# A first prologue whose rows are transposed by TensorE in place of DMA, on eight cores of a Trainium2 chip

## Chip, cores, metric

The kernel runs on the 8 cores of one Trainium2 chip (two dies, cores 0 to 3 and 4 to 7). Each core computes two of the sixteen sequences by itself; no data goes between cores. The metric is the device time in microseconds of the slowest core, lower is better.

## The reference

One pre-norm transformer layer over x of 16 sequences x 2048 tokens x 1024 (float32). h = layernorm(x), without weights. Then attention with 16 heads of 64 channels and a further 32 channels of rotary position (RoPE) per head:

```python
q_c = heads(h @ Wq); q_r = rope(heads(h @ Wqr))
latent = h @ Wkvd                       # 1024 -> 256
k_c = heads(latent @ Wku); v = heads(latent @ Wvu)
k_r = rope(h @ Wkr)                     # one for all heads
scores = causal(concat(q_c, q_r) @ concat(k_c, k_r).T / sqrt(96))
x = x + (softmax with exp(lobo_log) added to its denominator)(scores) @ v @ Wo
x = x + bitlinear_ffn(layernorm(x))     # 1024 -> 4096 -> 1024, ternary weights, 8-bit activations
```

The change lies wholly in the first three lines, for the first of a core's two sequences.

## The kernel before, in words

A core's program is a chain of blocks, one behind the other with a barrier between them: constants; the prologue of sequence 0; the attention of sequence 0; the prologue and the attention of sequence 1; the feed-forward part with the output projection. Each engine has its own instruction stream and they meet at semaphores only.

`stage_prologue(0)` is the part in question. It takes the 2048 tokens in NST = 16 row blocks of 128 and in four groups c of 512 tokens (four row blocks).

- SP issues the loads of the row blocks into `xb` (four buffers), one more each time that a block is normalised, and the DMA transposes of `hb` (two buffers) into `hT3`, where the hidden state stands with its 1024 channels on partitions. It issues the weights between them too: `wkvd`, `wkr2`, `wvu`, `wqp` (the first head pair), the tables `tabk` and `tabq`, `wku`. All go through SP's one queue, in that order.
- VectorE does `stats(i)` (two bn_stats and a bn_aggr) and `hidden(i)` (reciprocal, then (x - mean) * rs into `hb[i % 2]`), one block apart, and between them `rope(c)` (three products and sums and three copies of the rotary part of the keys) and `projected_q(c)`, which multiplies the two projected Q halves of a group by a table. These two stand behind blocks 10 and 14 for groups 0 and 1, and behind all blocks for 2 and 3.
- ScalarE does `root(i)` (the square root of the variance), seven blocks ahead of what else it does, and copies results out of PSUM: the latent (`a_lat`), V (two halves a block), and the keys (`key`).
- TensorE does, for each group c: the latent (16 matmuls of 512 columns, L503), kr (8, L515), and for each of the group's four row blocks n: V (4, L550), for n = 2 the keys (2, L216), and half a Q projection (4, L209). Group c waits for the transposes of its four row blocks.
- POOL clears rows 96 to 127 of the four key tiles `KT`, sets rows 96 to 98 to one, casts the weights to bf16 and moves the projected Q into `QT` (`q_evict`).

`S` is the whole PSUM, 8 banks of 512 float32 columns: latent in banks 0 and 1, keys 2, kr 3, V 4 and 5, the two Q halves in 6 and 7.

Of the kernel before, what the change touches and what calls it, by code (L numbers as in the profile page):

```python
# [21 lines left out]
E = 1024  # L22
H, DH, DR, DKV = 16, 64, 32, 256
INNER = 4096
NST = 16
# [29 lines left out]
def build_program():  # L55
# [82 lines left out]
    with nc.Block() as blk:  # L138
# [14 lines left out]
        def _(vector):  # L153
# [22 lines left out]
          for b in range(2)]  # L176
# [8 lines left out]
                                sem("a_std"), sem("a_h"))  # L185
    a_hT = sems("a_hT", 2)
    a_w_in, a_w = sems("a_w_in", 6), sem("a_w_bf16")
# [72 lines left out]
    def stage_prologue(s):  # L260
# [4 lines left out]
        if s == 0:  # L265
            xb = [sb("xb%d" % b, [128, E], F32, sc) for b in range(4)]
            hb = [sb("hb%d" % b, [128, E], BF16, sc) for b in range(2)]
# [6 lines left out]
        P0 = NPAIR * s  # L274
        with nc.Block() as blk:
            @blk.sync
            def _(sync):
# [5 lines left out]

                def load_w(b, name, buf):
                    sync.dma_start(
                        out=buf[:].rearrange("p (k n) -> p k n",
                                             n=d[name].shape[1]),
                        in_=d[name].rearrange("(k p) n -> p k n",
                                              p=128)).then_inc(a_w_in[b], 16)

                def load_tabk():
                    sync.dma_start(
                        out=tabk[64:128, :],
                        in_=d["c_tabk"][64:128, :]).then_inc(a_w_in[5], 16)

                if s == 1:
                    load_tabk()
                    return
                for i in range(4):
                    load_x(i)  # L300
                load_w(0, "wkvd", w32[0])
                for i in range(NST):
                    sync.wait_ge(a_h, i + 1)
                    need(sync, a_hT[i % 2], 16 * (i // 2))
                    sync.dma_start_transpose(
                        out=hT3[:, :, 128 * i:128 * i + 128],
                        in_=hb[i % 2][:]).then_inc(a_hT[i % 2], 16)
                    if i + 4 < NST:
                        load_x(i + 4)
                    if i == 0:  # L310
                        load_w(1, "wkr2", wr32)
                        load_w(2, "wvu", w32[1])
                    if i == 1:
                        load_wq(sync, 0)
                        load_tabk()
# [45 lines left out]
            def _(vector):  # L361
# [13 lines left out]
                def hidden(i):  # L375
# [34 lines left out]

                def projected_q(c):
                    if s == 0 and c == 0:
                        vector.wait_ge(a_tab, 16)
                    for m in (2 * c, 2 * c + 1):
                        q_times_table(
                            vector,
                            S[:, 3072 + 512 * (m % 2):3584 + 512 * (m % 2)],
                            8 * P0 + m, c)

                if s == 0:  # L420
                    vown.count(vector.memset(V3[:, :, DH:DH + 1], 1.0))
                    stats(0)
                    for i in range(1, NST):
                        stats(i)
                        hidden(i - 1)
                        if i in (10, 14):
                            rope((i - 10) // 4)
                            projected_q((i - 10) // 4)
                    hidden(NST - 1)
                for c in range(2 if s == 0 else 0, 4):  # L430
                    rope(c)
                    projected_q(c)
                if s == 1:
# [15 lines left out]
            def _(scalar):  # L449
# [6 lines left out]
                def key(m):  # L456
# [3 lines left out]
                    k_evict(scalar, 2, P0, hd, c)  # L460

                if s == 0:
                    scalar.wait_ge(vown.s, 1)
                    for i in range(7):
                        root(i)
                for c in range(4):
# [5 lines left out]
                    for n in range(4):  # L472
                        i = 4 * c + n
                        if s == 0 and i + 7 < NST:
                            root(i + 7)
                        for f in range(2):
# [8 lines left out]
                        if n == 2:  # L485
                            key(2 * c)
                    key(2 * c + 1)

            @blk.tensor
            def _(tensor):  # L490
                for c in range(4):
                    g = 4 * s + c
                    if s == 0:
                        for b in range(2):
                            tensor.wait_ge(a_hT[b], 16 * (2 * c + 2))
                    else:
# [25 lines left out]
                    def query(m, k0):  # L522
                        if k0 == 0:
                            tensor.wait_ge(wq_bf, P0 + 1)
                            need(tensor, q_tm, 8 * P0 + m - 1)
                        for k in range(k0, k0 + 4):
                            mm = q_matmul(
                                tensor, S[:, 3072 + 512 * (m % 2):
                                          3584 + 512 * (m % 2)],
                                P0, m % 2, c, k)  # L530
# [12 lines left out]
                    for n in range(4):  # L543
# [939 lines left out]
```

## Time and profile before

| | |
|---|---|
| median of 3 runs | 2755.83 us (2755.2 to 2988.3) |
| the profiled execution | 2766.86 us |
| its span, slowest core (4) | 2765.2 us |
| spans of the 8 cores | 2744.0 to 2765.2 us |
| TensorE busy over the span | 93% |
| VectorE, ScalarE, GpSimd busy | 64%, 45%, 22% |

The busy shares are means over stages with different limits; the prologue is the first 109 us of the span. Times in the rows below are microseconds from the start of the span of core 4, unless marked ns. A matmul's time in the profile has its way through the array in it: of back-to-back matmuls of 512 columns the next starts 0.216 us after the last at full clock, while a single one is shown with 0.38 us.

### The profile page before, as it was taken

The page shows a single profiled execution, that of the slowest core. Times are in us where ns is not written, and L with a number is a line of the kernel's source. Part 1 is how long each engine was busy: PE and PEld are TensorE (multiplying, and loading weights), DVE is VectorE, ACT ScalarE, POOL GpSimd, SP SyncE. Part 2 cuts the span into 40 slices and gives each one's busy share as a digit, 9 for nine tenths or more (in the row PEclk, how much of TensorE's full clock was granted, in tenths as well). Part 3 has the DMA queues.
Part 4 walks back from the last instruction along what each step waited for, and adds up shares of the span by engine and source line. Part 5 has one row for each costly group of instructions (what it writes and reads, how often), then busy time and mean ns, then how long its engine had stood idle before and what let it go on. Part 6 is the DMA issues. An engine that isn't in the chain of part 4 may idle for free.

```text
span 2765.2 us, 55862 instructions; the slowest of 8 cores (2744.0 to 2765.2 us)
## 1 busy us (share of the span) xinstructions
PE 2562.3 (93%) x16578; PEld 1282.4 (46%) x16578; DVE 1772.3 (64%) x3264; ACT 1235.1 (45%) x2026; POOL 610.6 (22%) x1060
## 2 busy tenths in 40 slices
PE   3899899898899999985999999999999999999997
PEld 1355555554455555552444444444444444444443
DVE  5798898884688888882655556455555555554642
ACT  2589888886588888883111111111111111111110
POOL 3444444431466666540000000000000000000000
PEclk9899999999899999998999999999999999999987
DMA  9456456464354554465223222222223232232321
GB/s 243 124 162 177 131 165 179 129 169 81 102 145 140 144 142 141 132 200 172 57 51 68 61 55 61 54 62 54 65 50 69 48 71 52 68 62 54 62 50 31
DMA packets 395807, 282.18 MB, mean 102 GB/s; under 512 B 312064, under 2 KB 353152, under 8 KB 394624
## 3 DMA queue, kind: packets, MB, share of 16 engines
q1 hardware_dynamic: 395520, 278.60, 39.5%
q8 instruction: 150, 2.46, 0.4%
q14 instruction: 137, 1.12, 0.1%
HBM read 175.78 MB, written 44.04 MB: 79 GB/s over the span
## 4 chain that ended last, share of the span: by engine, by line
PE 53%; DMA 1%; DVE 0%; issue 0%; ACT 0%; DVEq 0%; SPq 0%; ACTq 0%
PE psD L1289 16%; PE psG L1271 16%; PE psU L1271 16%; PE psO L1248 4%; DMA gqT<-gupq 0%; DMA xqT<-xq 0%; DMA aT<-a_scr 0%; DVE h L1356 0%; DVE xq L1367 0%; DVE fst L1326 0%; DVE osb L1417 0%; ACT L1300 0%; DVE x L1322 0%; DVE gup L1377 0%; DVE mx L1380 0%
## 5 line engine op out<-in xcount | busy, mean ns | idle before, releaser
L927 DVE TENSOR_REDUCE nmx<-S 128x1 f32<-128x512 f32 (+3 forms) x1280 | 725.5, 605 | 83.2 <-PE S L823 34.9
L1019 ACT ACTIVATE PT<-S 128x512 bf16<-128x512 f32 (+1 forms) x1152 | 604.4, 577 | 109.7 <-PE S L843 63.0
L1312 ACT ACTIVATE gates<-psG,fg 128x1024 f32<-128x1024 f32 x128 | 142.6, 1114 | 1047.5 <-PE psG L1271 1047.1
L823 PE MATMUL S<-KT,QT 96*128 96x512 bf16 (+3 forms) x1280 | 452.6, 357 | 32.8 <-DVE nmx L927 21.8
L1271 PE MATMUL psG<-w8g,xqT 128*128 128x512 fp8e4 x2048 | 468.8, 382 | 14.7 <-DMA xqT<-xq 14.7
L1289 PE MATMUL psD<-w8d,gqT 128*128 128x512 fp8e4 x2048 | 457.6, 385 | 13.0 <-DMA gqT<-gupq 13.0
L1271 PE MATMUL psU<-w8u,xqT 128*128 128x512 fp8e4 x2048 | 466.6, 381 | 0.0
L843 PE MATMUL S<-QT,KT 128*128 128x512 bf16 (+3 forms) x1280 | 430.4, 347 | 37.5 <-ACT PT L1019 35.7
L1377 DVE TENSOR_TENSOR gup<-psU,gates 128x1024 f32<-128x1024 f32 x128 | 156.8, 1225 | 436.4 <-PE psU L1271 436.4
L209 PE MATMUL S<-w8g,w8u 128*128 128x512 bf16 x1024 | 346.6, 380 | 1.2 <-DVE qtmp L224 1.2
L882 PEld LDWEIGHTS S<-V,PT 128*128 128x128 bf16 x4352 | 248.9, 97 | 177.2 <-issue 45.2
L1289 PEld LDWEIGHTS psD<-w8d,gqT 128*128 128x128 bf16 x2048 | 202.7, 99 | 262.8 <-issue 43.8
L1271 PEld LDWEIGHTS psG<-w8g,xqT 128*128 128x128 bf16 x2048 | 201.6, 99 | 261.3 <-issue 29.3
L882 PE MATMUL S<-V,PT 128*128 128x65 bf16 x4352 | 296.6, 193 | 23.3 <-DVE oS L957 22.2
L1271 PEld LDWEIGHTS psU<-w8u,xqT 128*128 128x128 bf16 x2048 | 201.2, 98 | 244.3 <-issue 11.5
L843 PEld LDWEIGHTS S<-QT,KT 128*128 128x128 bf16 x1280 | 124.7, 97 | 115.8 <-issue 69.9
L823 PEld LDWEIGHTS S<-KT,QT 96*128 96x128 bf16 x1280 | 125.4, 98 | 92.2 <-issue 67.3
L239 POOL TENSOR_TENSOR QT<-qtmp,qswp 32x512 bf16<-32x512 f32 x128 | 161.5, 1261 | 19.2 <-POOL QT L237 5.7
L1380 DVE TENSOR_REDUCE mx<-gup 128x1 f32<-128x1024 f32 x128 | 156.2, 1220 | 13.9 <-DVE gup L1377 0.9
L1417 DVE SCALAR_TENSOR_TENSOR osb<-psD,fd,x 128x1024 f32<-128x1024 f32 x32 | 41.1, 1284 | 156.9 <-PE psD L1289 156.9
L234 POOL COPY qswp<-qtmp 32x512 f32<-32x512 f32 x128 | 78.1, 610 | 267.4 <-DVE qtmp L224 260.7
L209 PEld LDWEIGHTS S<-w8g,w8u 128*128 128x128 bf16 x1024 | 98.7, 97 | 82.4 <-issue 10.5
(102 smaller groups left out, 2395.6 us busy)
## 6 DMA issues: line engine op xcount, KB each, us to landing
wr<-wgT SPq DMA_DIRECT2D x64, 512.0 KB, 5.5
wr<-wuT SPq DMA_DIRECT2D x64, 512.0 KB, 4.8
wr<-wdT SPq DMA_DIRECT2D x64, 512.0 KB, 4.8
w8u<-wqp SPq DMA_DIRECT2D x16, 1024.0 KB, 8.3
fx<-x SPq DMA_DIRECT2D x32, 512.0 KB, 5.5
out<-osb SPq DMA_DIRECT2D x32, 512.0 KB, 6.2
w_scr<-w8o SPq DMA_DIRECT2D x96, 128.0 KB, 1.7
xb<-x SPq DMA_DIRECT2D x16, 512.0 KB, 6.1
```

The lines of the kernel that those rows point to most:

```text
L209: return tensor.matmul(out=ps, lhsT=wqb[P % 2][:, a:a + 128], rhs=hT[:, T * k + 512 * c:T * k + 512 * (c + 1)], start=(k == 0), stop=(k == 7))
L239: gpsimd.tensor_tensor(q[64:96, cols], tq[64:96, :], qswp[64:96, :], ALU.add).then_inc(q_ev, 1)
L823: mm = tensor.matmul(out=bank(n % 3, w), lhsT=QT[P % 2][hd][0:96, 128 * i:128 * i + 128], rhs=KT[P % 2][hd][0:96, 512 * c:512 * c + w], st ...
L843: mm = tensor.matmul(out=slot(r, c0, c0 + w), lhsT=KT[P % 2][hd][:, 128 * j:128 * j + 128], rhs=QT[P % 2][hd][:, 512 * Q + off: 512 * (Q + ...
L882: mm = tensor.matmul(out=S[:, 3584 + 65 * t:3584 + 65 * t + 65], lhsT=pt(p, Q, hd, j, t), rhs=V3[:, H * j + 2 * p + hd, 0:65], start=(j == ...
L927: vector.tensor_reduce(out=nmx[U % 2][:, a:a + 1], in_=bank(n % 3, w), axis=AX.X, op=ALU.max, negate=True).then_inc(m_max, 1)
L1019: scalar.activation(out=PT[:, a:a + w], in_=slot(r, 0, w), func=AF.Exp).then_inc(slot_free, 1)
L1271: mm = tensor.matmul(out=ps[:, 512 * n:512 * (n + 1)], lhsT=xqT[t % 2][:, 128 * k: 128 * k + 128], rhs=wsb[:, a:a + 512], start=(k == 0), ...
L1289: mm = tensor.matmul(out=psD[:, 512 * n:512 * (n + 1)], lhsT=gqT[:, 128 * k:128 * k + 128], rhs=w8d[:, a:a + 512], start=(k == 0), stop=(k ...
L1312: scalar.activation(out=gates[u % 2][:], in_=psG[:], func=AF.Silu, scale=fg[:, t:t + 1]).then_inc(f_gate, 1)
L1377: vector.tensor_tensor(gup[:, q4], psU[:], gates[u % 2][:], ALU.mult).then_inc(f_gup, 1)
L1380: vown.count(vector.tensor_reduce(out=mx[:, Q:Q + 1], in_=gup[:, q4], axis=AX.X, op=ALU.max, apply_absolute_value=True))
```

## The change

For the first prologue alone (s = 0):

- The DMA transposes go. TensorE transposes each row block in 8 steps of 128x128 (`transposed_tokens`) into bank 7, read as bf16, and ScalarE copies the bank to `hT3` (`tokens`). The first four blocks are done ahead of the groups, block i + 4 at the end of row block i's work.
- `hb` has four buffers. VectorE waits for the transposes of the block four back.
- Bank 7 is taken, so both Q halves use bank 6, one after the other, and each waits for VectorE's product of the one before it.
- The roots stand two blocks ahead of the copies, within `tokens(i)`, ahead of the copy.
- VectorE's order is another: `rope(c)` behind `hidden(4c + 4)`, the products of the Q halves behind `hidden(4c + 5)` and `hidden(4c + 7)`; only group 3 is left for the end.
- ScalarE issues `wkvd`, `wkr2`, `wvu`, `wqp` and `tabk`, on its own DMA queue. SP issues x, `wku` behind x block 5, `tabq` behind x block 6, and the second `wqp`.
- POOL sets rows 96 to 127 of each `KT` to one in a single memset, in place of two. (The Q rows 99 to 127 are zero, so the product is the same.)

Its core, without declarations:

```diff
                 for i in range(4):
                     load_x(i)
-                load_w(0, "wkvd", w32[0])
                 for i in range(NST):
-                    sync.wait_ge(a_h, i + 1)
-                    need(sync, a_hT[i % 2], 16 * (i // 2))
-                    sync.dma_start_transpose(
-                        out=hT3[:, :, 128 * i:128 * i + 128],
-                        in_=hb[i % 2][:]).then_inc(a_hT[i % 2], 16)
                     if i + 4 < NST:
+                        sync.wait_ge(a_h, i + 1)
                         load_x(i + 4)
-                    if i == 0:
-                        load_w(1, "wkr2", wr32)
-                        load_w(2, "wvu", w32[1])
                     if i == 1:
-                        load_wq(sync, 0)
-                        load_tabk()
+                        sync.wait_ge(a_w, 1)
+                        load_w(sync, 3, "wku", w32[0])
                     if i == 2:
-                        sync.wait_ge(a_w, 1)
-                        load_w(3, "wku", w32[0])
-                    if i == 3:
                         sync.dma_start(out=tabq[:],
                                        in_=d["c_tabq"]).then_inc(a_tab, 16)
...
                             gown.count(gpsimd.memset(KT[b][h][96:128, :],
-                                                     0.0))
-                            gown.settle(gpsimd)
-                            gown.count(gpsimd.memset(KT[b][h][96:99, :],
                                                      1.0))
...
-                    need(vector, a_hT[i % 2], 16 * (i // 2))
+                    need(vector, a_tp, i - 3)
                     vector.tensor_scalar(
-                        out=hb[i % 2][:], in0=xb[i % 4][:],
+                        out=hb[i % 4][:], in0=xb[i % 4][:],
...
                     stats(0)
-                    for i in range(1, NST):
-                        stats(i)
-                        hidden(i - 1)
-                        if i in (10, 14):
-                            rope((i - 10) // 4)
-                            projected_q((i - 10) // 4)
-                    hidden(NST - 1)
-                for c in range(2 if s == 0 else 0, 4):
+                    for i in range(NST):
+                        if i + 1 < NST:
+                            stats(i + 1)
+                        hidden(i)
+                        c = i // 4 - 1
+                        if c >= 0 and i % 4 == 0:
+                            rope(c)
+                        if c >= 0 and i % 4 == 1:
+                            projected_q(2 * c)
+                        if c >= 0 and i % 4 == 3:
+                            projected_q(2 * c + 1)
+                for c in range(3 if s == 0 else 0, 4):
                     rope(c)
-                    projected_q(c)
+                    projected_q(2 * c)
+                    projected_q(2 * c + 1)
...
+                def tokens(i):
+                    if i + 2 < NST:
+                        root(i + 2)
+                    scalar.wait_ge(a_tp, i + 1)
+                    scalar.copy(
+                        out=hT3[:, :, 128 * i:128 * i + 128],
+                        in_=S[:, 3584:4096].bitcast(BF16).rearrange(
+                            "p (k t) -> p k t", k=8)).then_inc(a_hT, 1)
+
                 if s == 0:
+                    load_w(scalar, 0, "wkvd", w32[0])
                     scalar.wait_ge(vown.s, 1)
-                    for i in range(7):
-                        root(i)
+                    root(0)
+                    load_w(scalar, 1, "wkr2", wr32)
+                    load_w(scalar, 2, "wvu", w32[1])
+                    root(1)
+                    load_wq(scalar, 0)
+                    load_tabk(scalar)
+                    for i in range(4):
+                        tokens(i)
...
                         if n == 2:
                             key(2 * c)
+                        if s == 0 and i + 4 < NST:
+                            tokens(i + 4)
                     key(2 * c + 1)
...
+                def transposed_tokens(i):
+                    tensor.wait_ge(a_h, i + 1)
+                    need(tensor, a_hT, i)
+                    for k in range(8):
+                        mm = tensor.transpose(
+                            S[:, 3584 + 64 * k:3648 + 64 * k].bitcast(BF16),
+                            hb[i % 4][:, 128 * k:128 * k + 128], c_ident[:])
+                    mm.then_inc(a_tp, 1)
+
+                if s == 0:
+                    for i in range(4):
+                        transposed_tokens(i)
                 for c in range(4):
                     if s == 0:
-                        for b in range(2):
-                            tensor.wait_ge(a_hT[b], 16 * (2 * c + 2))
+                        tensor.wait_ge(a_hT, 4 * c + 4)
...
-                            need(tensor, q_tm, 8 * P0 + m - 1)
+                            need(tensor, q_tm, 8 * P0 + m - s)
+                        b = 6 if s == 0 else 6 + m % 2
...
                         query(2 * c + n // 2, 4 * (n % 2))
+                        if s == 0 and i + 4 < NST:
+                            transposed_tokens(i + 4)
```

## Rows read from the trace of the kernel before

**Rows 1.** Spans and mean granted clock of the dies.

```profile
die 0 (median of its cores): 2747.2 us, clock 0.982
die 1 (median of its cores): 2761.0 us, clock 0.975
```

**Rows 2.** Windows of core 4: busy us of each engine, TensorE's granted clock, DMA share, GB/s.

```profile
8.00:18.00 10.00, 0.00 (x0) 0.00 (x0) 6.11 (x11) 1.87 (x3) 9.40 (x6) 1.00 0.97 279
76.00:80.00 4.00, 3.80 (x10) 1.29 (x11) 3.66 (x8) 2.86 (x7) 0.00 (x0) 0.59 0.87 219
80.00:92.00 12.00, 12.00 (x56) 5.28 (x55) 11.00 (x21) 5.64 (x11) 7.54 (x7) 1.00 0.35 68
46.00:61.00 15.00, 14.64 (x60) 6.19 (x61) 10.25 (x21) 5.62 (x13) 1.28 (x1) 1.00 1.08 306
61.00:79.00 18.00, 13.98 (x57) 5.25 (x56) 14.83 (x30) 8.00 (x18) 5.10 (x6) 0.94 1.10 241
...
92.00:105.00 13.00, 13.00 (x61) 5.68 (x59) 4.68 (x9) 6.62 (x12) 7.20 (x9) 1.00 0.00 0
```

**Rows 3.** TensorE's timeline: start, duration, line, matmuls, [idle time before and releaser].

```profile
46.36 5.09 PE L503 MATMUL S<-w8g,wosb 128*128 128x512 bf16 x16 [46.36 <-DMA w8g<-hb]
51.38 1.91 PE L515 MATMUL S<-w8g,wosb 128*64 128x512 bf16 x8
...
60.57 3.62 PE L503 MATMUL S<-w8g,wosb 128*128 128x512 bf16 x16
...
76.20 1.50 PE L550 MATMUL S<-wosb,w8u 128*128 128x512 bf16 x4 [2.34 <-ACT V L479]
77.50 1.91 PE L209 MATMUL S<-w8g,w8u 128*128 128x512 bf16 x4
79.21 4.06 PE L503 MATMUL S<-w8g,wosb 128*128 128x512 bf16 x16
...
92.39 3.62 PE L503 MATMUL S<-w8g,wosb 128*128 128x512 bf16 x16
...
104.27 1.03 PE L209 MATMUL S<-w8g,w8u 128*128 128x512 bf16 x4
109.77 0.26 PE L823 MATMUL S<-KT,QT 96*128 96x128 bf16 x1 [4.47 <-PEq L275]
```

**Rows 4.** VectorE's timeline: stats, hidden, rope, the products with the table.

```profile
11.15 1.29 DVE L365 BATCH_NORM_STATS2 bst<-xb 128x6 f32<-128x512 f32 x2 [3.12 <-DMA xb<-x]
...
32.59 0.81 DVE L381 TENSOR_SCALAR hb<-xb,mv,rs 128x1024 bf16<-128x1024 f32 x1 [6.72 <-DMA w8g<-hb]
...
52.44 1.29 DVE L365 BATCH_NORM_STATS2 bst<-xb 128x6 f32<-128x512 f32 x2 [0.50 <-DMA xb<-x]
...
55.12 1.29 DVE L365 BATCH_NORM_STATS2 bst<-xb 128x6 f32<-128x512 f32 x2
...
61.74 0.69 DVE L392 TENSOR_TENSOR kra<-S,tabk 32x512 f32<-32x512 f32 x1
...
64.77 1.29 DVE L224 TENSOR_TENSOR qtmp<-S,w8u 128x512 f32<-128x512 f32 x2
```

**Rows 5.** DMA: x loads and their median us to landing; the longest early issue on SP.

```profile
xb<-x SPq DMA_DIRECT2D x16, 512.0 KB, 6.1
...
20.36 5.02 SPq L305 DMA_TRANSPOSE w8g<-hb  x1
```

**Rows 6.** Groups by line and shape: busy us, mean ns, idle before.

```profile
L479 ACT CAST V<-S 128x512 bf16<-128x512 f32 x32 | 17.1, 585 | 7.8 <-PE S L550 7.8
...
L335 POOL MEMSET KT<- 3x2048 bf16 x4 | 7.6, 1894 | 0.5
...
L468 ACT CAST w8u<-S 128x1024 bf16<-128x1024 f32 x4 | 4.0, 1012 | 15.2 <-PE S L503 15.2
```

**Rows 7.** TensorE, four matmuls of 128x128 in a row, in the attention.

```profile
114.89 0.63 PE L895 MATMUL S<-sb_c_ident,msp 128*128 128x128 bf16 x4
...
604.41 0.39 PE L895 MATMUL S<-sb_c_ident,msp 128*128 128x128 bf16 x4
```

More of the change, by code:

```diff
@@ L185, in build_program @@
                                 sem("a_std"), sem("a_h"))
-    a_hT = sems("a_hT", 2)
+    a_tp, a_hT = sem("a_transposed"), sem("a_hT")
     a_w_in, a_w = sems("a_w_in", 6), sem("a_w_bf16")
@@ L266, in stage_prologue @@
             xb = [sb("xb%d" % b, [128, E], F32, sc) for b in range(4)]
-            hb = [sb("hb%d" % b, [128, E], BF16, sc) for b in range(2)]
+            hb = [sb("hb%d" % b, [128, E], BF16, sc) for b in range(4)]
             bst = sb("bst", [128, 2 * 12], F32, sc)
@@ L274, in stage_prologue, with load_w, load_tabk @@
         P0 = NPAIR * s
+        def load_w(eng, b, name, buf):
+            eng.dma_start(
+                out=buf[:].rearrange("p (k n) -> p k n",
+                                     n=d[name].shape[1]),
+                in_=d[name].rearrange("(k p) n -> p k n",
+                                      p=128)).then_inc(a_w_in[b], 16)
+        def load_tabk(eng):
+            eng.dma_start(
+                out=tabk[64:128, :],
+                in_=d["c_tabk"][64:128, :]).then_inc(a_w_in[5], 16)
         with nc.Block() as blk:
@@ L282, in load_x @@
                             a_x_in[i % 4], 16)
[L284 to L294, printed above, removed]
                 if s == 1:
-                    load_tabk()
+                    load_tabk(sync)
                     return
@@ L300, in _ @@
                     load_x(i)
-                load_w(0, "wkvd", w32[0])
                 for i in range(NST):
-                    sync.wait_ge(a_h, i + 1)
-                    need(sync, a_hT[i % 2], 16 * (i // 2))
-                    sync.dma_start_transpose(
-                        out=hT3[:, :, 128 * i:128 * i + 128],
-                        in_=hb[i % 2][:]).then_inc(a_hT[i % 2], 16)
                     if i + 4 < NST:
+                        sync.wait_ge(a_h, i + 1)
                         load_x(i + 4)
-                    if i == 0:
-                        load_w(1, "wkr2", wr32)
-                        load_w(2, "wvu", w32[1])
                     if i == 1:
-                        load_wq(sync, 0)
-                        load_tabk()
+                        sync.wait_ge(a_w, 1)
+                        load_w(sync, 3, "wku", w32[0])
                     if i == 2:
-                        sync.wait_ge(a_w, 1)
-                        load_w(3, "wku", w32[0])
-                    if i == 3:
                         sync.dma_start(out=tabq[:],
@@ L409, in rope, with projected_q @@
                             in_=KT[0][0][64:96, 512 * c:512 * (c + 1)]))
-                def projected_q(c):
-                    if s == 0 and c == 0:
+                def projected_q(m):
+                    if s == 0 and m == 0:
                         vector.wait_ge(a_tab, 16)
[L414 to L418, printed above, removed]
+                    b = 6 if s == 0 else 6 + m % 2
+                    q_times_table(vector, S[:, 512 * b:512 * (b + 1)],
+                                  8 * P0 + m, m // 2)
                 if s == 0:
@@ L473, in _ @@
                         i = 4 * c + n
-                        if s == 0 and i + 7 < NST:
-                            root(i + 7)
                         for f in range(2):
@@ L524, in query @@
                             tensor.wait_ge(wq_bf, P0 + 1)
-                            need(tensor, q_tm, 8 * P0 + m - 1)
+                            need(tensor, q_tm, 8 * P0 + m - s)
+                        b = 6 if s == 0 else 6 + m % 2
                         for k in range(k0, k0 + 4):
                             mm = q_matmul(
-                                tensor, S[:, 3072 + 512 * (m % 2):
-                                          3584 + 512 * (m % 2)],
+                                tensor, S[:, 512 * b:512 * (b + 1)],
                                 P0, m % 2, c, k)
```

## The prediction

> **What bounds the kernel now.** I read the spans of the cores first [rows 1]: die 1, with the slowest core, is 14 us behind die 0 at a slightly lower clock, so the cores of one run differ by more than the sum below. The windows [rows 2] and TensorE's timeline show a first prologue that ends with TensorE's last matmul at 105.3 us [rows 3]; after it comes 2655 us of attention and feed-forward that the diff doesn't touch. Of the waits one is large: TensorE's first matmul stands 46.4 us behind the DMA transposes of the first four row blocks [rows 3]. In its timeline [rows 3] the reader is to see four groups of 512 tokens beginning at 46.4, 60.6, 79.2 and 92.4 us: 14.2, 18.6, 13.2 and 12.9 us. The last is what TensorE needs alone (58 matmuls at 0.22 us each); the first holds a start at 1.2 GHz, the second waits of TensorE. So the prologue is 46 us of start, 52 us of work and 7 us of waits and slow clock, and the stages behind start when it ends: a microsecond here is a microsecond of the total, and no more than about 50 us could be had.
>
> In VectorE's timeline [rows 4] the 16-row-block pipeline is seen: a block takes 2.68 us where nothing waits (52.44 to 55.12), but the early ones wait for transposes (6.72 us ahead of the one at 32.59) and for x. DMA is full: in 8 to 18 us its share is 0.97 at 279 GB/s, in 61 to 79 us 1.10 [rows 2].
>
> **Part by part.** *Transposes leave DMA.* In 80 to 92 us nearly all DMA traffic is transposes, 68 GB/s at a share of 0.35 [rows 2], that is 194 GB/s at full share against 288 for loads in 8 to 18 us. Sixteen of 0.26 MB cost some 21 us of the DMA engines, and that goes. What remains is 15.7 MB: 8.4 of x, the rest weights and tables. At 279 GB/s that is 56 us, still more than VectorE needs to begin, so loads stay a limit until about 45 us. The Trainium skill (Advanced Engine Details and Errata, section X-Bar Transpose (TRN2)) says that transposes move as fast as ordinary transfers; by that only 15 us would be freed. The row disagrees, and the row decides; by the page the case for the change would be weaker still.
>
> *Weights issued by ScalarE.* They ran behind x on SP's queue; now wkvd (1 MB) competes with x blocks 0 to 3 (2 MB). No row shows two queues at once: either x is first as before (block 0 at 11.15 us [rows 4]) or it has half the rate and lands near 13 us. I take 13. ScalarE also issues wkr2, wvu, wq and tabk ahead of its roots. An issue is 0.4 to 0.8 us, but with much outstanding one took 5.02 us [rows 5]; behind it root(2) and VectorE's hidden(2) would stand. I take nothing for it, as SP's first five went through unhindered, and keep 0 to 5 us.
>
> *First latent matmul.* The row block 3 needs stats(4) before it in VectorE's order, so x block 4, asked for after hidden(0) (about 19 us) and 6.1 us under way [rows 5]: 25; stats and hidden 2.7: 27.7; its copy on ScalarE stands behind root(5), which needs stats(5) (1.6): 29.3; root 0.3, copy 1.0 [rows 6] and handovers: TensorE starts its first group at 31 to 32 us in place of 46.4. This is the gain, 14 us.
>
> *Where it goes.* In the new order rope(c) stands on VectorE ahead of stats(4c+6), and it needs kr of group c. So for group c+1 VectorE can't run ahead while TensorE computes group c, as it does now (blocks to 9 are done before rope(0) at 61.74 [rows 4]). And each copy out of the bank stands behind root(i+2), so behind stats(i+2). From rope(c) to the next latent: rope 3.03 (61.74 to 64.77), three pairs of stats and hidden 8.04, two products with the table 1.4, stats(4c+9) 1.6 [rows 4], root 0.3, copy 1.0 [rows 6], six handovers of 0.1: 16.0 us. With latent 3.55 and kr 1.9 ahead of it [rows 3], a group's period is 21.5 us; now it is 18.6 at its worst. For the last of the three, stats of blocks 16 and 17 don't exist: about 19.3.
>
> Rope(0) waits for kr(0), 32 plus 5.1 at 1.2 GHz plus 1.9 = 39, and for tabk, the last of ScalarE's loads. Ahead of tabk go x 0 to 5, ScalarE's 4.2 MB and, at half share, wku, x6 and some of tabq: near 9 MB, at 279 GB/s from 8.3 us on: 40. So rope(0) at 39.5, the second latent at 55.5, the third at 77.0, the fourth at 96.3, its end at 109.2 (12.9, as now) against 105.3: **+3.9 us**. The tail to the attention's first matmul (4.5 us [rows 3]) stays.
>
> *TensorE's additions.* 128 transposes: the rows nearest are groups of four 128x128 matmuls, 0.39 us at 2.4 GHz, 0.63 at 1.2 [rows 7], so 0.62 to 1.06 us per block, 10 to 17 us in all. They fill time in which TensorE waits for VectorE; were that cover gone, they would be 0.65 us a block on the path. A transposed read out of PSUM as bf16 has no row: between 0.59 (128x512) and 1.01 us (128x1024) [rows 6]; I take the latter, same element count. It adds 4 us a group to a ScalarE that is busy 6.6 of 13 us in 92 to 105 [rows 2]: room enough.
>
> *Single Q bank.* query(2c+1) waits for the product of 2c, 0.7 us, beside value and key matmuls (1.3 us): nothing. *Memsets:* four of 1.9 us [rows 6] go; POOL then waits for wkvd anyway (cast at about 18), which nothing yet needs: nothing. wku is now waited for on SP after x5: x6 stands behind it, it lands near 36, needed at about 42.
>
> *Clock.* At 76.2 us TensorE came back from a wait of 2.34 us and ran at 1.2 GHz: four matmuls 1.91 in place of 1.03, granted clock 0.59 in 76 to 80 us [rows 2, 3]. Ahead of each later latent the new order leaves about 2.5 us idle. A latent that starts slow costs 5.09 against 3.62, 1.5 us [rows 3]. Two such: 0 to 3; I take 1.5.
>
> Sum: -14 at the first latent, +18 in the groups, +1.5 clock: **+5.4 us**. The profiled execution took 2766.9 us (span 2765.2), 11 above the median of 2755.8; the sum is a difference within it, so it goes on the median: **2761.2 us**.
>
> **Rivals.** *A: TensorE stays fed.* If VectorE's order doesn't bind (copies and ropes find their inputs early), groups cost 12.9 plus 4 x 0.65 = 15.5: 32 + 1.5 + 3 x 15.5 + 12.9 = 93, 12 us earlier: 2743.5. For it: TensorE, not VectorE, has the most work in 92 to 105 us [rows 2]. Against: rope must wait for kr in program order, which no speed removes. *B: slower, by the clock.* TensorE is idle about a quarter of each group; if after each wait over 2 us it stays at 1.2 GHz, latent and kr take 10.9 at most in place of 5.5 and 7.5 at least, on the path three times: +2 to +5 each, and the last group +1.5: 2766 to 2772. It decides if the idle time ahead of a latent is over the 2.34 us seen. *C: ScalarE's issues block* for the 5.02 us once seen and roots come late: rope(0) at 43 to 44: 2765. *D: loads come faster without transposes*: at the 306 GB/s of 46 to 61 us [rows 2] tabk is there at 37.7 and rope(0) waits for kr at 39 or, with blocks 4 and 5 faster too, 37.7: 2 us earlier, 2759; it lies in my forecast's own range. The Trainium skill (DMA: Bandwidth & Descriptors, section Issuing engines are not separate DMA queues) says that a second issuing engine saves issue time only, since all share the same 16 DMA engines; by it D is worth only what the transposes free. No row here shows two queues.
>
> **How the numbers follow.** Forecast with D (2755 to 2766): 0.57. A: 0.15. B: 0.18. C: 0.10. The range cuts about a tenth on each side: 2746 to 2770. A measurement of this kernel can tell about 2% (55 us) from no change; the whole wait that the change attacks is 46 us, so all cases lie within: faster 0.01, same 0.97, slower 0.02 (a lower clock in the attention behind it, which no step here causes).
>
> **What the changed profile would show.** The first latent at 31 to 32 us; rope(0) idle ahead of it on DMA tabk or kr; the latents of L503 at 55, 77, 96; VectorE's idle time in the prologue released by kr, no longer by DMA w8g; copies waiting with their roots for stats. Wrong if the second latent comes before 50 or the period is under 18 us: then rope or root doesn't bind. If the attention's first matmul moves and the total doesn't, something behind absorbs it.

## The result: slower by 0.8%, outside the range

The changed kernel took 2775.97 us (median of four runs, 2775.4 to 2776.4). Against runs of the kernel before on the same chip the ratio is 1.0078, 95% interval 1.0063 to 1.0093: slower, by some 21.5 us. Every ratio here is of fast runs alone, since in some runs of most kernels the cores of one die or of both had a lower granted clock and took longer. I had predicted +5.4 us, 2761.2, with 2746 to 2770 as the range. The sign was right; the size was four times too small, and the time lies 6 us outside the range.

The profiled execution took 2776.4 us. The dies are level here, unlike before [rows 1]; so cores are compared by a mark inside the program, the attention's first matmul. Before it came at 104 to 114 us (mean of the eight cores 108.9), after at 125.4 to 129.1 (mean 127.7): 18.8 us of the 21.5 are lost in the first prologue.

```profile
die 0 (median of its cores): 2769.8 us, clock 0.979
die 1 (median of its cores): 2768.6 us, clock 0.981
```

TensorE's timeline of core 1, the slowest of the changed kernel (start, duration, line, operation, [idle time ahead and releaser]). The profile names a buffer by the tensor it lies in: `w8g` is the hidden state `hT3`, `wosb` the cast weights, `w8u` the latent, the Q weights and `tabq`. L501 are the transposes, L520 the latents of the four groups, L842 the attention's first matmul:

```profile
20.16 1.01 PE L501 MATMUL S<-sb_c_ident,hb 128*128 128x128 bf16 x8 [20.16 <-DVE hb L368]
...
34.36 1.01 PE L501 MATMUL S<-sb_c_ident,hb 128*128 128x128 bf16 x8 [4.88 <-ACT w8g L456]
36.95 6.12 PE L520 MATMUL S<-w8g,wosb 128*128 128x512 bf16 x16 [1.58 <-ACT w8g L456]
43.00 1.91 PE L532 MATMUL S<-w8g,wosb 128*64 128x512 bf16 x8
...
50.03 1.87 PE L209 MATMUL S<-w8g,w8u 128*128 128x512 bf16 x4 [4.15 <-POOL w8u L331]
...
54.25 1.75 PE L209 MATMUL S<-w8g,w8u 128*128 128x512 bf16 x4
...
66.74 4.89 PE L520 MATMUL S<-w8g,wosb 128*128 128x512 bf16 x16 [2.88 <-ACT w8g L456]
...
90.12 5.14 PE L520 MATMUL S<-w8g,wosb 128*128 128x512 bf16 x16 [3.11 <-ACT w8g L456]
...
111.69 3.61 PE L520 MATMUL S<-w8g,wosb 128*128 128x512 bf16 x16 [1.35 <-ACT w8g L456]
...
129.05 0.27 PE L842 MATMUL S<-KT,QT 96*128 96x128 bf16 x1 [4.46 <-PEq L288]
```

Beside [rows 3] the reader is to see this: the first latent is 9 us earlier (46.4 to 37.0), and the gain is gone at the second, which is 6 us later (60.6 to 66.7). Then each group adds its share: periods of 23.4 and 21.6 us in place of 18.6 and 13.2, and the later latents wait for ScalarE's copy (w8g) where they had waited for nothing, and run slower.

VectorE's timeline of the same core (L352 statistics, L368 hidden, L379 rope's first product, L388 its sum, L224 a product for Q):

```profile
11.64 1.29 DVE L352 BATCH_NORM_STATS2 bst<-xb 128x6 f32<-128x512 f32 x2 [3.46 <-DMA xb<-x]
...
31.33 1.29 DVE L352 BATCH_NORM_STATS2 bst<-xb 128x6 f32<-128x512 f32 x2 [4.98 <-DMA xb<-x]
...
49.07 0.69 DVE L379 TENSOR_TENSOR kra<-S,tabk 32x512 f32<-32x512 f32 x1 [12.20 <-DMA tabk<-c_tabk]
...
50.59 1.67 DVE L388 TENSOR_TENSOR KT<-kra,krb 32x512 bf16<-32x512 f32 x1
...
56.11 0.69 DVE L224 TENSOR_TENSOR qtmp<-S,w8u 128x512 f32<-128x512 f32 x1 [0.38 <-PE S L209]
...
58.53 1.78 DVE L368 TENSOR_SCALAR hb<-xb,mv,rs 128x1024 bf16<-128x1024 f32 x1 [0.18 <-DVE rs L364]
...
65.43 1.75 DVE L368 TENSOR_SCALAR hb<-xb,mv,rs 128x1024 bf16<-128x1024 f32 x1 [0.18 <-DVE rs L364]
73.58 0.69 DVE L379 TENSOR_TENSOR kra<-S,tabk 32x512 f32<-32x512 f32 x1 [6.40 <-PE S L532]
...
97.21 0.69 DVE L379 TENSOR_TENSOR kra<-S,tabk 32x512 f32<-32x512 f32 x1 [6.65 <-PE S L532]
```

Against [rows 4], VectorE stood idle for 12.2 us ahead of rope(0), until its table came (kr(0), the other thing it waits for, was done 4.2 us before that, at 44.9), and the next ropes 6.4 and 6.7 us waiting for kr. No statistics run in that time, though x is there for most of it (block 6 landed at 39.5): it is the program's order that stops VectorE. The next rows are of ScalarE's queue, ScalarE and GpSimd:

```profile
13.79 4.61 ACTq L277 DMA_DIRECT2D w<-wvu  x1
...
19.56 5.21 ACTq L284 DMA_DIRECT2D tabk<-c_tabk  x1
24.87 0.29 ACT L442 ACTIVATE sd<-mv,epsc 128x1 f32<-128x1 f32 x1 [5.45 <-DVE mv L357]
...
47.99 1.89 POOL L331 CAST w8u<-w8u 128x2048 bf16<-128x2048 f32 x1 [15.15 <-DMA w8u<-wqp]
...
58.50 1.26 POOL L239 TENSOR_TENSOR QT<-qtmp,qswp 32x512 bf16<-32x512 f32 x1 [0.15 <-POOL QT L237]
...
65.38 1.26 POOL L239 TENSOR_TENSOR QT<-qtmp,qswp 32x512 bf16<-32x512 f32 x1
```

And the DMA view by queue (packets, MB, share of the 16 engines; q1 is SP's queue, q10 ScalarE's), of 20 to 26 us and then of 32 to 38 us, and its issues (KB each, median us to landing), answering to [rows 5]:

```profile
q10 hardware_dynamic: 1161, 1.43, 73.8%
q1 hardware_dynamic: 122, 0.46, 20.9%
...
q1 hardware_dynamic: 349, 1.48, 79.8%
q10 hardware_dynamic: 301, 0.43, 24.6%
...
xb<-x SPq DMA_DIRECT2D x10, 512.0 KB, 10.9
...
w8u<-wqp ACTq DMA_DIRECT2D x1, 1024.0 KB, 28.7
...
tabk<-c_tabk ACTq DMA_DIRECT2D x1, 512.0 KB, 29.4
```

In 20 to 26 us ScalarE's queue, with wkr2, wvu, wq and tabk outstanding, got 76% of the bytes, and x block 4, asked for at 20.1, landed at 31.3. In 32 to 38 us it is the reverse: the two queues moved about as many packets each, of 4.2 KB on SP's and 1.4 KB on ScalarE's (bytes over packets), so ScalarE's got 22% of the bytes. Wq and tabk, asked for at 19.2 and 19.6 us, landed at 48 and 49. The Trainium skill (DMA: Bandwidth & Descriptors, section Queues, rings and completion order) says that each DMA engine takes the queues in turn, a packet at a time. If the profile's packets are the page's, the later window agrees with it (349 and 301 packets); the earlier one (122 and 1161) doesn't, and why the share turned stays open.

### The profile page after: what moved, and what is told of

Same layout as the page of the kernel before. It is cut to its first block, busy times and chain, and to the rows that moved or that the text cites. A ratio compares the mean times of both kernels' runs of the same rounds, so it can differ in the third digit from the quotient of the medians.

```text
span 2774.8 us, 56134 instructions; the slowest of 8 cores (2760.8 to 2774.8 us)
## 1 busy us (share of the span) xinstructions
PE 2569.4 (93%) x16706; PEld 1291.5 (47%) x16706; DVE 1772.1 (64%) x3264; ACT 1250.0 (45%) x2042; POOL 600.4 (22%) x1056
## 4 chain that ended last, share of the span: by engine, by line
PE 52%; DMA 1%; DVE 0%; issue 0%; ACT 0%; DVEq 0%; SPq 0%; ACTq 0%
PE psD L1308 16%; PE psG L1290 16%; PE psU L1290 16%; PE psO L1267 4%; DMA gqT<-gupq 0%; DMA xqT<-xq 0%; DMA aT<-a_scr 0%; DVE h L1375 0%; DVE xq L1386 0%; DVE fst L1345 0%; DVE osb L1436 0%; ACT L1319 0%; DVE gup L1396 0%; DVE x L1341 0%; DVE mx L1399 0%
## 5 line engine op out<-in xcount | busy, mean ns | idle before, releaser
L842 PE MATMUL S<-KT,QT 96*128 96x512 bf16 (+3 forms) x1280 | 451.0, 355 | 34.8 <-DVE nmx L946 22.9
L1308 PE MATMUL psD<-w8d,gqT 128*128 128x512 fp8e4 x2048 | 449.9, 381 | 13.5 <-DMA gqT<-gupq 13.5
L842 PEld LDWEIGHTS S<-KT,QT 96*128 96x128 bf16 x1280 | 125.2, 98 | 93.0 <-issue 67.7
L1399 DVE TENSOR_REDUCE mx<-gup 128x1 f32<-128x1024 f32 x128 | 156.2, 1220 | 13.2
```

What stands on the lines that cost most here:

```text
L842: mm = tensor.matmul(out=bank(n % 3, w), lhsT=QT[P % 2][hd][0:96, 128 * i:128 * i + 128], rhs=KT[P % 2][hd][0:96, 512 * c:512 * c + w], st ...
L1308: mm = tensor.matmul(out=psD[:, 512 * n:512 * (n + 1)], lhsT=gqT[:, 128 * k:128 * k + 128], rhs=w8d[:, a:a + 512], start=(k == 0), stop=(k ...
L1399: vown.count(vector.tensor_reduce(out=mx[:, Q:Q + 1], in_=gup[:, q4], axis=AX.X, op=ALU.max, apply_absolute_value=True))
```

## The experiments

My theory after the result: two causes, the order written down for VectorE and ScalarE (rope(c) ahead of the next blocks, root(i+2) ahead of the copy), and the loads on ScalarE's queue, with the clock as a third. The rivals were that one of them does all, or that the transposes on TensorE themselves cost the time. A table of all runs; the last column is the attention's first matmul, mean of the eight cores of the profiled run, and it strays by 2 us for kernels that hardly differ. The intervals of e1 to e4 overlap with one another and with that of the changed kernel, so among these five the totals settle nothing, and the argument rests on the timelines.

| kernel | ratio to before | 95% interval | first matmul |
|---|---|---|---|
| before | 1 | | 108.9 |
| after | 1.0078 | 1.0063 to 1.0093 | 127.7 |
| e1: after, weights on SP | 1.0053 | 1.0032 to 1.0073 | 124.5 |
| e2: after, root behind copy | 1.0049 | 1.0032 to 1.0066 | 121.5 |
| e3: e2 and rope later | 1.0059 | 1.0042 to 1.0076 | 125.6 |
| e4: after, TensorE kept busy | 1.0065 | 1.0045 to 1.0085 | 125.4 |
| e5: before, weights on ScalarE | 1.0022 | 1.0013 to 1.0032 | 113.3 |
| e6: after, new order | 1.0023 | 1.0011 to 1.0035 | 113.0 |
| e7: e6, weights on SP | 1.0014 | 0.9985 to 1.0044 | 107.1 |
| e8: before, four row buffers | 1.0001 | 0.9990 to 1.0012 | 110.9 |
| e9: e7, tabk later | 0.9992 | 0.9981 to 1.0004 | 107.7 |
| e10: before, half the memsets | 0.9985 | 0.9973 to 0.9997 | 107.3 |

**e1, the loads back on SP.** The weights are issued by SP where the kernel before has them, all else stays:

```
-                    load_w(scalar, 1, "wkr2", wr32)
-                    load_w(scalar, 2, "wvu", w32[1])
...
-                    load_wq(scalar, 0)
-                    load_tabk(scalar)
+                    if i == 1:
+                        load_wq(sync, 0)
+                        load_tabk(sync)
```

> The changed kernel, with all weights and tables issued by SP again, in the order of the kernel before, none by ScalarE. Theory Q (with two queues the small packets of ScalarE's weights get far less than half of the bytes, and its issues block it): tabk lands near 38 us in place of 49, ScalarE's first roots come without the waits of 4.6 and 5.2 us, rope(0) starts near 40 and the attention's first matmul moves from 129 to about 119 us; total about 10 us below the changed kernel, some 11 above the kernel before. Rival O (only the order of VectorE and ScalarE costs): rope(0) then waits for kr and starts where it did, within 2 us; the total stays at +21 us.

Measured: 3.2 us of the prologue, where I had looked for 10. Timeline of core 1, TensorE, VectorE and SP's queue:

```profile
37.99 6.30 PE L522 MATMUL S<-w8g,wosb 128*128 128x512 bf16 x16 [10.67 <-ACT w8g L463]
...
34.85 1.28 DVE L359 BATCH_NORM_STATS2 bst<-xb 128x6 f32<-128x512 f32 x2 [9.01 <-DMA xb<-x]
...
46.24 0.69 DVE L386 TENSOR_TENSOR kra<-S,tabk 32x512 f32<-32x512 f32 x1 [8.34 <-PE S L534]
...
20.54 7.68 SPq L284 DMA_DIRECT2D tabk<-c_tabk  x1
```

Rope(0) no longer waits for its table, and comes 3 us earlier. But the first latent is no earlier: tabk's issue held SP's queue for 7.7 us, x block 5 came behind it, and the fourth block's copy stands behind root(5), which needs block 5's statistics. So kr(0) ends at 46.2, no earlier than before, and what the loads give is cut off by the order.

**e2, the root behind the copy.**

```
                 def tokens(i):
-                    if i + 2 < NST:
-                        root(i + 2)
                     scalar.wait_ge(a_tp, i + 1)
...
+                    if i + 2 < NST:
+                        root(i + 2)
```

> The changed kernel, with root(i + 2) behind ScalarE's copy of block i in place of ahead of it. Theory O (each copy stands behind a root that needs stats two blocks on): the copy of a group's last block comes some 1.9 us earlier (stats 1.6, root 0.3), twice; the third has no such root; the start is as it was. Attention's first matmul at 125 us, total 4 us below the changed kernel. Rival (the copies aren't what the group waits for, VectorE's blocks are): no change within 1 us.

TensorE of core 1:

```profile
65.91 3.61 PE L520 MATMUL S<-w8g,wosb 128*128 128x512 bf16 x16 [1.35 <-ACT w8g L454]
...
86.11 3.61 PE L520 MATMUL S<-w8g,wosb 128*128 128x512 bf16 x16 [1.35 <-ACT w8g L454]
...
105.95 3.61 PE L520 MATMUL S<-w8g,wosb 128*128 128x512 bf16 x16 [1.35 <-ACT w8g L454]
```

Every later latent waits 1.35 us in place of about 3 and takes 3.61 in place of 5: with the shorter wait the low clock is gone too. Periods 20.2 and 19.8; 6 us of prologue in all, more than the 4 forecast, since the faster latents came with it. Rope(0) waits for tabk as before (50.35 us on this core).

**e3, rope behind the blocks as well.** On top of e2, rope(c) goes from behind the first block of the group to behind the fourth.

```
-                        if c >= 0 and i % 4 == 0:
-                            rope(c)
...
                         if c >= 0 and i % 4 == 3:
                             projected_q(2 * c + 1)
+                            rope(c)
```

> The changed kernel with the root behind the copy and rope(c) behind the second product of group c in place of behind hidden(4c + 4), so that VectorE needs nothing of group c ahead of hidden(4c + 5). Theory O: the period from latent to latent falls from 23.4 to 17 to 18 us, rope(0) no longer holds VectorE until tabk lands at 49, though the first Q half still waits for wq (48 plus its cast); attention's first matmul near 112 to 115 us, total 13 to 16 us below the changed kernel. Rival Q (loads alone): the start doesn't move, since wq lands at 48, and the periods stay over 21.

A miss: I had looked for 112 to 115 us at the mark, and at 125.7 it was worse than e2. ScalarE's timeline of core 0:

```profile
89.25 0.29 ACT L441 ACTIVATE sd<-mv,epsc 128x1 f32<-128x1 f32 x1 [6.23 <-DVE mv L357]
...
90.17 1.01 ACT L473 CAST w8u<-S 128x1024 bf16<-128x1024 f32 x1
```

The latent's copy out of PSUM (L473) had been ready since TensorE ended the latent at 86.9; it stood behind a root whose statistics were now behind rope on VectorE. The wait had only changed its owner. With rope moved on VectorE, the roots on ScalarE have to move with it.

**e4, the clock by itself.** Twelve spare matmuls on done data ahead of groups 1 to 3, where TensorE waits anyway.

```
+                    if s == 0 and c > 0:
+                        need(tensor, a_lat, g)
+                        for k in range(12):
+                            tensor.matmul(
+                                out=S[:, 0:512], lhsT=c_ident[:],
...
```

> The changed kernel, with 12 matmuls of 512 columns without use (2.6 us at full clock, into the latent's bank, which the latent overwrites) ahead of the wait for the row blocks of groups 1 to 3, so that TensorE is busy while it waits. Theory clock: the latents of groups 1 and 2 take 3.6 in place of 4.9 and 5.1 us, and what follows later in a group at half clock does too: total 3 to 5 us below the changed kernel. Rival: the slow clock only fills time in which TensorE would wait for VectorE, total within 1 us, or longer where the matmuls run over.

TensorE of core 0; L514 are the spare ones:

```profile
62.95 2.75 PE L514 MATMUL S<-w8g,sb_c_ident 128*128 128x512 bf16 x12
66.19 3.61 PE L527 MATMUL S<-w8g,wosb 128*128 128x512 bf16 x16 [0.49 <-ACT w8g L456]
...
88.14 3.61 PE L527 MATMUL S<-w8g,wosb 128*128 128x512 bf16 x16 [0.37 <-ACT w8g L456]
```

The latents run at full clock; the periods go from 24.1 and 21.6 us to 22.0 and 21.2, and the mean of the first matmuls is 2.3 us earlier. That is the best figure here for what the clock costs in this order; the total (1.0065 against 1.0078, from two runs) can't confirm it.

**e5, the loads alone, in the kernel before.** SP keeps x and the transposes, ScalarE issues wkvd, wkr2, wvu, wq and tabk as in the changed kernel.

> The kernel before with one part of the change alone: wkvd, wkr2, wvu, wqp and tabk issued by ScalarE among its first roots, DMA transposes and all else kept. Theory Q (packets of two queues take turns, so ScalarE's packets of 1 KB get a quarter of the bytes beside x's of 4 KB, and its issues block its roots): tabk and wq land about 10 us later than in the kernel before (39.6 and 37 us), ScalarE stands 4 to 5 us in an issue twice; but x and the transposes have SP's queue to themselves, so the first latent comes earlier than 46 us, near 40, and waits for wq afterwards; total +2 to +6 us. Rival (the issuing engine is of no account): total within 1 us of before, landings as before.

The total came as expected (about +6 us), but by luck, as the steps to it didn't: the first latent came at 47.5 to 54.0 us over the cores in place of 40, and wq and tabk landed at 40.2 and 42.4 us on core 0, 3 us later than in the kernel before and not 10. Core 0, SP's queue and TensorE:

```profile
26.99 9.31 SPq L304 DMA_TRANSPOSE w8g<-hb  x1
...
53.11 5.77 PE L512 MATMUL S<-w8g,wosb 128*128 128x512 bf16 x16 [53.11 <-POOL wosb L340]
```

The second transpose's issue took 9.3 us with ScalarE's loads outstanding (7.9 to 10.2 over the cores; 5.0 in [rows 5], though the fourth transpose of the kernel before, at 34.5 us, took 6.4), and x and every transpose stood behind it. The releaser that the last row names is a coincidence: that latent waits for the first cast only, done 27 us before; the wait that ended last was the fourth transpose, issued at 45.61 and landed 7.3 us later.

**e6, a new order on both engines.** Rope(c) behind the fourth block's hidden; roots behind copies, and those of the next group's second and third block behind the latent's copy, ahead of which they would wait. The first product for Q goes behind the third block's hidden (not shown).

```
-                        if c >= 0 and i % 4 == 0:
-                            rope(c)
...
                         if c >= 0 and i % 4 == 3:
+                            rope(c)
                             projected_q(2 * c + 1)
...
+                    r = i + 2 if i < 3 else (i + 3 if i % 4 < 2 else NST)
+                    if r < NST:
+                        root(r)
...
+                    if s == 0 and c < 3:
+                        root(4 * c + 5)
+                        root(4 * c + 6)
```

> The changed kernel with another order on VectorE and ScalarE alone: the roots of blocks 4c + 5 and 4c + 6 behind the latent's copy of group c, the next two behind the copies of blocks 4c + 4 and 4c + 5, none ahead of a copy; the first product of Q behind hidden(4c + 6), rope(c) and the second behind hidden(4c + 7). Theory O: nothing that a group needs stands behind rope or a root, the period is what TensorE needs, 15.5 to 17 us in place of 23.4 and 21.6; the start stays bound by wq's landing at 48 us plus its cast (50). Attention's first matmul at 50 + 9 + 2 x 16.5 + 17 = 109 us, the total that of the kernel before within 3 us. Rival (the transposes themselves cost it, through TensorE's and ScalarE's load): periods over 20 us, total at least +10 us.

TensorE of core 1:

```profile
62.09 3.61 PE L523 MATMUL S<-w8g,wosb 128*128 128x512 bf16 x16 [1.38 <-ACT w8g L453]
...
78.78 3.61 PE L523 MATMUL S<-w8g,wosb 128*128 128x512 bf16 x16 [1.37 <-ACT w8g L453]
...
94.82 3.61 PE L523 MATMUL S<-w8g,wosb 128*128 128x512 bf16 x16 [1.35 <-ACT w8g L453]
```

Periods 16.7 and 16.0 us: close to the 15.5 that rival A had for a fed TensorE. With the same transposes and the same loads, 14.7 us of the prologue's 18.8 are back, and the total goes from 1.0078 to 1.0023. So the order is the large cause, and the transposes on TensorE are not. The 14.7 hold the clock's part, as the latents run at full clock here, and no run tells apart what else differs from e3: the places of the roots, of the first product, and of rope ahead of the second. The forecast of the end was a miss: 113.0 us and 6 us over the kernel before, where I had 109 and at most 3.

**e7, the order and the loads on SP together.**

> The order of the run before this and the weights issued by SP, as in the first experiment. If both causes hold and add up: wq is cast by 41 us, so group 0 goes on 8 us earlier, attention's first matmul near 100 us, total 5 to 10 us below the kernel before. If the loads don't matter once the order is right: the same as the run before this within 2 us.

Core 1, TensorE, VectorE, GpSimd:

```profile
29.49 4.96 PE L525 MATMUL S<-w8g,wosb 128*128 128x512 bf16 x16 [1.35 <-ACT w8g L460]
...
58.36 3.61 PE L525 MATMUL S<-w8g,wosb 128*128 128x512 bf16 x16 [1.37 <-ACT w8g L460]
...
35.81 1.29 DVE L359 BATCH_NORM_STATS2 bst<-xb 128x6 f32<-128x512 f32 x2 [8.98 <-DMA xb<-x]
...
40.92 1.89 POOL L338 CAST w8u<-w8u 128x2048 bf16<-128x2048 f32 x1 [6.46 <-DMA w8u<-wqp]
```

Now the first latent is 17 us earlier than in the kernel before, more than the 14 that the prediction had for it. The second is 2 us earlier only (60.6 to 58.4; 3.8 in the mean of the eight cores): the first group takes 28.9 us, waiting for x block 5 (9.0 us), for wq, and for x again. The total is that of the kernel before within the interval, not 5 to 10 us below it (five of its seven runs took 2753 to 2760 us and two 2772 and 2781, hence the wide interval); 100 us for the first matmul, which I had looked for, was a miss by 7.

**e8, four row buffers in the kernel before.** Only hb goes from two buffers to four; the transposes stay on DMA.

> The kernel before with four row buffers and nothing else: a block's normalisation waits for the transpose of the block four back. The 16.4 us that VectorE waits for transposes go. If they are on the path to the first latent: it starts at 38 to 40 us in place of 46 and the total falls by 4 to 7 us. Rival (the queue is full, and the transposes of blocks 2 and 3 stand behind the weights issued ahead of them anyway): within 2 us.

The first latent comes at 46.5 to 47.6 us over the cores, no earlier than the 43.5 to 46.8 of the kernel before, and the total stays at 1.0001. VectorE's waits for transposes [rows 4] are gone, and waits for x stand in their place (7.8 us ahead of block 5 on core 4): they cost nothing by themselves, and more buffers don't make the transposes land earlier.

**e9, is it the order of the loads or the bytes?** e7 with tabk behind x block 6 and wku behind x block 7.

> The kernel of e7_order_sp_weights with the loads in another order on SP's queue: tabk behind x block 6, wku and tabq behind x block 7 (before: tabk behind wq, ahead of x block 6, and the issue of tabk alone held SP's queue for 7.1 us, so x block 5 landed... and its stats came 9.0 us late, and the cast of wq at 40.9 us held TensorE 5.7 us). Theory (in e7 the first group is bound by the order of loads): the wait of 9 us ahead of the stats of block 5 goes to under 4, the cast of wq comes at 35 to 38, the second latent of core 1 at 50 to 54 in place of 58.4, the attention's first matmul at 101 to 105 (mean of cores 107.1 in e7), ratio to before 0.997 to 0.999. Rival (the bytes bind, some 9 MB by 45 us in whatever order): the first group still takes 27 us or more, because wku or the late tabk becomes what the rope or the keys wait for: second latent at 57 to 60, ratio 1.000 to 1.002, no better than e7.

Core 1, TensorE and VectorE:

```profile
58.89 3.61 PE L526 MATMUL S<-w8g,wosb 128*128 128x512 bf16 x16 [1.36 <-ACT w8g L461]
...
32.67 1.29 DVE L360 BATCH_NORM_STATS2 bst<-xb 128x6 f32<-128x512 f32 x2 [5.85 <-DMA xb<-x]
...
49.48 0.69 DVE L224 TENSOR_TENSOR qtmp<-S,w8u 128x512 f32<-128x512 f32 x1 [2.73 <-DMA w8u<-c_tabq]
```

Block 5 came 3 us earlier, though its wait fell to 5.9 and not under 4, and wq's cast too (37.96, as the theory said); but the cast of wku hardly moved (46.96 to 46.67), tabq became a wait of 2.7 us, and the second latent stayed at 58.9. The rival holds for the profile. The total's interval touches 1 and is about that of e7: nothing gained.

**e10, the memsets alone, in the kernel before.**

> The kernel before with one edit of the change alone: the four memsets of 0 over rows 96 to 127 of the key buffers are gone, the memsets of 1 cover all 32 rows. Theory (as predicted: worth nothing, GpSimd then waits for wkvd anyway): first latent at 46 to 47 us, attention's first matmul at 107 to 111, ratio 0.999 to 1.001. Rival (the memsets hold GpSimd's first cast, and so a chain behind it): the cast of wkvd comes earlier and the attention's first matmul 2 to 8 us earlier, ratio 0.997 to 0.999.

GpSimd of core 4:

```profile
22.51 1.89 POOL L338 CAST wosb<-w 128x2048 bf16<-128x2048 f32 x1 [7.63 <-DMA w<-wkvd]
```

The four memsets less turn into a wait of 7.6 us for wkvd, as forecast; the first cast starts at 22.5 in place of 23.1. The total is 4 us lower and its interval (1 to 7 us) just leaves out none, so the ratio lies where the rival had it (0.997 to 0.999). But the first latent comes at 45.6 us in the mean of the eight cores, as before: the profile shows no chain that would carry the gain. I don't call it one, and it stays open.

## Why the prediction was wrong

The structure held, and sizes failed: the landing of the loads most of all. Each step against core 1 of the changed kernel:

| step | predicted | measured |
|---|---|---|
| x block 0's statistics | 13 | 11.6 |
| first latent | 31.5 | 36.95 |
| rope(0) | 39.5 | 49.07 |
| from rope(c) to the next latent | 16.0 | 17.7, then 16.5 |
| from latent to rope | 5.45 | 6.8, then 7.1 |
| third latent behind the second | 21.5 | 23.4 |
| fourth behind the third | 19.3 | 21.6 |
| the last group | 12.9 | 12.9 |

**The step that failed: the landing of ScalarE's loads.** I put tabk at 40 us, "near 9 MB, at 279 GB/s", with the two queues at half share. The rate was right (10.5 MB moved in 8 to 44 us, 291 GB/s), but 11.0 MB had moved by 49 us, when tabk was there, where I had counted 9; the share was wrong: SP's queue had a quarter of the bytes where x block 4 needed them, and then ScalarE's had a quarter where wq and tabk did. Tabk landed at 49, and rope(0) came 9.6 us late: of the 15.4 us by which the prologue's end is behind my 109.2, the largest part. The 9.6 are not the table's alone. Kr(0) was done at 44.9 (43.00 and 1.91 above), 5.4 us late. And wq, which the prediction gave no wait at all, held TensorE's first part of Q for 4.15 us; the second part ended at 56.0, and VectorE's product at 56.11 waited 0.38 us for it. So on this core a table in time by itself would have been worth little. e1 shows it from the other side: with the table and wq in time rope(0) comes 3 us earlier, and then waits for kr.

**The first latent** failed by 5.4 us, by the same cause in another place. x block 4 was asked for at 20.1 us, about as I had it, but took 11.2 us to land in place of the 6.1 of [rows 5] (a median over all 16 blocks; over the eight of the first 45 us it is 7.1). Because rope(0) had to wait for tabk in any case, this is inside the 9.6. Restored alone (e1) the loads didn't bring it back, restored with the order (e7) they did: 29.5.

**ScalarE's issues.** I took nothing and kept up to 5 us as rival C. They did block, 4.6 and 5.2 us, and root(2) came only at 24.87. On the path this cost nothing: VectorE lost 1 us and then waited for x block 4 until 31.33. Rival C's mechanism was there; its price was in the landing, not in the issue.

**The clock.** I had 1.5 us on the latents, of 0 to 3. Both middle latents began at the low clock and took 4.9 and 5.1 us against 3.6, and the granted clock was 0.90 in 62 to 79 us and 0.79 in 79 to 92. That adds 1.4 and 1.6 us; e4 gives 2.3 us back. Twice my value, at the edge of my bounds. Rival B had 2 to 5 us for each of three groups: too dear. Its terms, added up again, give 2767 to 2776 us in place of the 2766 to 2772 that it states, so its upper end meets the measured time; that is luck, as the clock gave 3 us of the miss and the loads 9.6.

**VectorE beside GpSimd.** The other 2.8 us (1.7, 0.5 and 0.6 over my terms in the three groups) are the interval from rope to latent. In it hidden took 1.75 us in place of 0.81 on one or two blocks of each group, where it overlaps GpSimd's product for Q (58.50 and 65.38 us above), and rope's sum at 50.59 took 1.67 in place of 0.68, beside GpSimd's cast of wku (49.83 to 51.72); other terms were a little smaller than I had them. The kernel before has it as often (mean 1.06 us a block, after 1.11), but there VectorE wasn't on the path; I took 0.81 from the one row where nothing overlapped. The Trainium skill (SBUF — State Buffer, section SBUF: two separate sides) has VectorE and GpSimd share a pair of ports: an instruction of VectorE in a two-port mode, or with two inputs in SBUF beside a GpSimd instruction that reads SBUF, and one of GpSimd lock each other out for their whole length. The rows agree, with 0.95 us more for hidden beside 1.26 and 0.99 for rope's sum (two inputs in SBUF) beside the cast, if hidden (one input) is in such a mode, which no row shows.

So +3.9 became +19.3 at the prologue's end (105.3 to 124.6 on the slowest cores): 9.6 more by the landing of the loads, 3.0 by the clock, 2.8 by VectorE. The 2 us that are left to the total's 21.5 I can't place; the prologues of the kernel before spread more than that (104 to 114 us).

**What held.** The gain at the first latent is real (e7: 17 us) and the order gives it back: rope waits for kr and table in program order, the copies for their roots. e6 is the direct proof, 14.7 us. The single Q bank costs nothing that a row shows (no wait of TensorE in the changed prologue is put down to VectorE's product), nor do the memsets, but for e10's open 4 us. Rival A's time was never reached, since the bytes of the first 50 us bind even when the order doesn't (e7, e9): of e7's 17 us, 2 to 4 are left at the second latent. No version with the transposes on TensorE beats the kernel before by more than the measurement tells.

## What to carry to other kernels

Taking a wait away from the start of a pipeline is worth what the next limit leaves: sum the bytes that must land by each later mark before counting on the gain. An in-order engine that gets a step with a late input (rope, root) ahead of ready work turns that lateness into everybody's; look at the order on each engine that takes part. Moving the roots on ScalarE gave 6 us (e2); moving rope on VectorE as well, with the roots left where they were, took 4 of them back (e3); moving both in step gave 14.7 (e6). And a second DMA queue isn't a second road, nor a fair one: give each load a deadline, and bound its landing by what both queues have outstanding, not by half of the rate.

## What the hardware showed that I had not expected

- With two queues at work the bytes were shared 0.46 to 1.43 MB (20 to 26 us) and then 1.48 to 0.43 MB (32 to 38 us), SP's first; a load of 0.5 MB took 29.4 us to land, against 11.6 us when it was issued by SP in the kernel before.
- Some issues took long with several loads outstanding, on either queue: 4.6 and 5.2 us on ScalarE's, 7.7 on SP's (e1), and 7.9 to 10.2 for a transpose behind another queue's loads (e5).
- A TensorE that had waited 2.88 us began its latent at the low clock (4.89 us), one that had waited 1.35 us did not (3.61): the second and the fourth latent of the changed kernel on core 1. The wait's length doesn't settle it: on core 3 the third latent ran at full clock (3.61) behind a wait of 2.95 us.
